# Feed-forward low parts moved from GpSimd to VectorE in a two-layer windowed-attention kernel

**Profile.** How to read it: one execution, slowest core, us unless ns; L and a number is a source line. 1 busy time by engine, 2 the same in 40 slices (tenths; PEclk the granted TensorE clock), 3 DMA queues, 4 the chain that set the end, 5 groups by cost and what they waited for, 6 DMA issues and landing times. The chain is left out here.

```text
span 1824.3 us, 35020 instructions
## 1 busy us (share of the span) xinstructions
PE 1638.1 (90%) x11012; PEld 882.0 (48%) x11128; DVE 1272.1 (70%) x2814; ACT 1110.1 (61%) x2406; POOL 588.0 (32%) x791
## 2 busy tenths in 40 slices
PE   3569999969999999999999999999999999778996
PEld 2534444425445454454554545545455454434665
DVE  8744454356867869678686786867868678439996
ACT  4824343446767667676676667766677567437773
POOL 0537575603314234142341423414224142310000
PEclk9889999989999999999999999999999999899998
DMA  3741313150221312213132321221211212410200
GB/s 102 203 134 53 105 52 99 48 124 20 55 46 23 69 23 46 46 23 69 23 82 58 83 64 23 46 46 34 58 28 41 46 34 74 82 35 23 69 25 35
DMA packets 77302, 107.13 MB, mean 59 GB/s; under 512 B 10856, under 2 KB 52920, under 8 KB 76984
## 3 DMA queue, kind: packets, MB, share of 16 engines
q1 hardware_dynamic: 75064, 102.16, 22.1%
q0 software_dynamic: 2176, 4.19, 1.3%
HBM read 57.70 MB, written 14.90 MB: 40 GB/s over the span
## 5 line engine op out<-in xcount | busy, mean ns | idle before, releaser
L2114 POOL TENSOR_SCALAR norm_work<-norm_work,inv_sums 128x256 f32<-128x256 f32 x512 | 257.4, 515 | 222.1 <-DVE inv_sums L1787 221.3
L2006 ACT ACTIVATE norm_work<-masked,neg_top 128x256 f32<-128x256 f32 x512 | 255.1, 500 | 87.7 <-DVE neg_top L1779 76.7
L2122 POOL TENSOR_TENSOR wide<-hidden,wide 128x512 bf16<-128x512 f32 x80 | 108.4, 1355 | 559.9 <-ACT wide L2050 559.9
L1779 DVE CUSTOM_DVE_ANT_0 masked<-banks,mask 128x256 f32<-128x256 f32 x496 | 188.2, 419 | 20.4 <-PE banks L1478 13.4
L1496 PE MATMUL banks<-ident,norm_work 128*128 128x128 f32 x1024 | 154.6, 283 | 25.3 <-POOL norm_work L2114 15.9
L100 PE MATMUL banks<-oT,layer_parts 128*128 128x512 bf16 x448 | 170.8, 381 | 0.8
L99 PE MATMUL banks<-oT,layer_parts 128*128 128x512 bf16 x432 | 164.7, 381 | 5.4 <-issue 2.1
L98 PE MATMUL banks<-oT,layer_parts 128*128 128x512 bf16 x432 | 165.0, 382 | 3.9 <-DVE oT L1852 3.9
L1496 PEld LDWEIGHTS banks<-ident,norm_work 128*128 128x128 f32 x1024 | 110.9, 141 | 76.5 <-POOL norm_work L2114 29.5
L1512 PE MATMUL banks<-wide,V 128*64 128x128 f32 x2048 | 140.1, 279 | 0.0
L1704 DVE TENSOR_TENSOR with_cos<-raw,rope 128x1024 f32<-128x1024 f32 x64 | 92.5, 1446 | 58.9 <-ACT raw L1966 58.9
(11 more groups left out here) (332 smaller groups left out, 3554.0 us busy)
## 6 DMA issues: line engine op xcount, KB each, us to landing
halves_swapped<-raw SPq DMA_DIRECT2D x256, 128.0 KB, 2.3
rope<-in_rope SPq DMA_DIRECT2D x64, 256.0 KB, 4.6
late<-in_weights SPq DMA_DIRECT2D x16, 523.0 KB, 5.3
next_layer<-late SPq DMA_DIRECT2D x16, 261.5 KB, 3.9
tk_x<-in_x SPq DMA_DIRECT2D x8, 512.0 KB, 4.4
layer_parts<-lags SPq DMA_DIRECT2D x8, 512.0 KB, 7.9
gate_branch<-ACC SPq DMA_DIRECT2D x8, 512.0 KB, 3.2
end_loads<-in_x SPq DMA_DIRECT2D x8, 512.0 KB, 3.9
```

The lines of the kernel that those rows point to most:

```text
L1779: v.tensor_tensor_reduce(masked(u, e), ps[:, bank, at:at + 2 * WINDOW], mask_first[:, :] if first and w == 0 else mask[:, :], 1.0, -MASKED ...
L2006: f(probs[:, u % (DEEP + 1), e, :], masked(u, e), ACT.Exp, scale=-1.0, bias=neg_top[:, u % DEEP, e:e + 1], accum_out=sums[:, w, h:h + 1]). ...
L2114: g.tensor_scalar(probs[:, u % (DEEP + 1), e, :], probs[:, u % (DEEP + 1), e, :], inv_sums[:, w, 2 * p + e:2 * p + e + 1], 1.0, ALU.mult, ...
L2122: g.tensor_tensor(hh[:, LO, j, :], hidden[:, j % 2, :], hh[:, HI, j, :], ALU.subtract)\
```

**Old kernel.**

- time, median of 3 (us): 1829.37 (1825.07 to 1830.98)
- profiled execution, its own time (us): 1826.03
- its span (us), granted clock: 1824.3, 0.974
- PE busy: 1638.1 us, 90%
- DVE busy: 1272.1 us, 70%
- ACT busy: 1110.1 us, 61%
- POOL busy: 588.0 us, 32%
- POOL's low parts (80 of them): 108.4 us, 1355 ns each

**Task.**

```python
def _layer(x, wqkv, qs, ksc, wo, lg, lb, w1, b1, w2, b2):
    h = shift_token(x)
    q, k, v = split(h @ wqkv)                    # 8 heads of 64
    q, k = rotary_xpos(l2norm(q) * qs, l2norm(k) * ksc)
    o = local_attention(q, k, v)                 # window 128, looks one window back
    x = x + o @ wo
    h = layernorm(shift_token(x)) * lg + lb
    a, g = jnp.split(h @ w1 + b1, 2, axis=-1)    # 682 columns each
    h = a * jax.nn.gelu(g, approximate=False)
    return x + h @ w2 + b2
```

**Patch.** The five low parts of a turn's full tiles are computed by DVE, with the same operation, and POOL's `split_hidden` is gone. Each stands in DVE's list one operation or more behind its `hidden_tile`, so that ACT can make the high part meanwhile. The wait of tile j for the low part of tile j-2 stays, now for DVE's own earlier work.

```diff
@@ queries_and_keys_and_feed_forward(n)
                 with_cosines(n + 1, 2)
                 hidden_tile(n, 0)
                 with_sines(n + 1, 2)
+                low_part(n, 0)
                 with_cosines(n + 1, 3)
                 hidden_tile(n, 1)
                 rotate(n + 1, 2)
+                low_part(n, 1)
                 hidden_tile(n, 2)
                 with_sines(n + 1, 3)
+                low_part(n, 2)
                 hidden_tile(n, 3)
                 scale_unit(n + 1, 2)
+                low_part(n, 3)
                 rotate(n + 1, 3)
                 hidden_tile(n, 4)
                 last_hidden_tile(n)
+                low_part(n, 4)
                 scale_unit(n + 1, 3)
                 last_low_part(n)
@@ DVE
+            def low_part(n, j):
+                now(dve, hh_hi, n, j + 1)
+                v.tensor_tensor(hh[:, LO, j, :], hidden[:, j % 2, :], hh[:, HI, j, :], ALU.subtract).then_inc(hh_lo.sem, 1)
@@ transform, the last turn
                     for j in range(FFT - 1):
                         hidden_tile(n, j)
+                        if j >= 1:
+                            low_part(n, j - 1)
                     last_hidden_tile(n)
+                    low_part(n, FFT - 2)
                     last_low_part(n)
@@ POOL
-            def split_hidden(n):
-
-                for j in range(FFT - 1):
-                    now(pool, hh_hi, n, j + 1)
-                    g.tensor_tensor(hh[:, LO, j, :], hidden[:, j % 2, :], hh[:, HI, j, :], ALU.subtract)\
-                        .then_inc(hh_lo.sem, 1)
@@ turn
-                split_hidden(n)
```

**After the run.** Run time went up by 0.58%.

The changed kernel takes 1838.28 us (median of 6, 1836.01 to 1841.29) against 1826.21 us for the kernel before in the same comparison (1824.73 to 1830.98): a ratio of 1.0058, 95% interval 1.0046 to 1.0071. The ratios in this document are the estimates that belong to these intervals and not quotients of the medians, which would be 1.0066 here. Its profiled execution has a span of 1834.2 us at a granted clock of 0.973.

A forecast was written before the change was run, and what follows sets the result against it. TensorE was taken to bound the feed-forward part. Waits of 0.4 us at the second scores and 0.3 us in the attention's chain, 0.7 us in each of 15 turns, add 10 us: 1838 us, range 1827 to 1848 us.

The forecast's parts named there:

- That TensorE is the pace there and POOL is not on the path: Feed-forward part of a turn: TensorE issues without a gap and bounds the kernel; POOL's low parts are off its path.
- That the sixteenth turn, with VectorE mostly idle, does not move: Fifteen turns have VectorE's rotary work woven into the feed-forward; the sixteenth has not and should keep its time.
- What goes: VectorE's three rotary operations lose the stretch from POOL's low parts: about 31 us in all, 2.1 us a turn.
- What comes: Five low parts on VectorE, each holding its queue some 0.65 us: 3.3 us a turn.
- discount: VectorE's net lateness at the last scale of the keys, 1.2 us, put at 1.0 us as first waits absorb part.
- The keys against the second scores: Second scores need the last keys' scale, 1.0 us late against 0.64 us of slack: TensorE waits some 0.4 us.
- The later masks: Next attention's masks start 1.0 us later; its first units' chain leaves TensorE little slack: another 0.3 us.
- That the two waits add: TensorE's 0.4 us at the second scores plus 0.3 us in the attention's chain: 0.7 us in each of 15 turns.
- The other side, 1822 us: VectorE comes out earlier, TensorE's waits on the attention's chain shrink 0.5 us a turn; faster by over 0.3%: chance 0.12.
- The forecast of 1838 us: Whole kernel: 10 us lost over 15 turns, range 1827 to 1848 us; slower by over 0.3%: chance 0.58.

**Why the prediction was right.**

The main cause of the 0.58% is that VectorE, which was full in the woven feed-forward, comes out of it about 0.9 us later in each of fifteen turns, while TensorE has only 0.50 us of slack at the next chunk's second scores, which need the last scale of the keys, and about 0.2 us at a later place, where it turns the third unit's attention weights over and needs VectorE's copy of the first unit's; TensorE loses 0.7 us a turn, 10.5 us in all. The numbers that show it: a spare pass of 0.60 us a turn on VectorE in the kernel before, with everything else left, alone costs 0.31% (0.20 to 0.41), and with one of the five low parts (0.60 us of VectorE) taken back to POOL no loss is left (ratio 0.9999, 0.9988 to 1.0010).

- **That TensorE is the pace there and POOL is not on the path.** Right. POOL lost 108 us of work and the kernel got slower; with three of the low parts on POOL again VectorE was 0.46 us earlier than in the kernel before, and the time stayed (1.0005).
- **That the sixteenth turn, with VectorE mostly idle, does not move.** Right: from its first hidden tile to the end of the run it is 232.7 us before and after.
- **What goes: 31 us of stretch of the rotary passes, 2.1 us a turn.** Right: the three groups went from 265.1 to 233.6 us, 31.5 us.
- **What comes: five low parts at 0.65 us, 3.3 us a turn.** Right in kind, somewhat too large: each holds the queue for 0.60 us, 3.0 us in all. So VectorE's net lateness is 0.9 us, where 1.2 us by the sum and 1.0 us by a discount had been put. The discount was for early waits that would take some up; in the turn looked at the stretch of 0.97, 0.30 and 0.85 us against 3.0 us gives 0.88 us without it, so the 1.0 us came near by an excess and a discount that nearly cancelled.
- **The keys against the second scores: 0.64 us of slack, 0.4 us of wait.** The wait was there, 0.39 us, but its two terms were both too large. The lateness is 0.90 and not 1.0 us; and the 0.64 us between the end of the scale and the scores hold 0.14 us that the hand-over takes, which leaves 0.50 us of slack. With 0.64 us the wait would have been 0.26 us. With the keys' scale moved ahead of the fifth low part the wait was gone, though the time was not.
- **The later masks: another 0.3 us.** The size was right, 0.28 us, but no row had been worked out for it, so that is luck in part, and the step was named too loosely. It had been put on the chain of mask, exponential, division and turning. What PE waits for is VectorE's own queue further on: the turning of the third unit needs VectorE's copy of the first unit's turned weights, which stands behind the masks and the addition of the result. With the keys' wait removed the trace names that copy, 0.45 us of idle time.
- **That the two waits add, 0.4 and 0.3 us.** Their sum was right, the picture was not: both pay off one lateness, and whoever removes only the first finds it all at the second (with the keys' scale early the ratio was still 1.0060). What a turn loses is the larger of two numbers, the lateness of the keys less 0.50 us and the lateness of that copy less about 0.2 us. In the change the second is the larger, 0.67 us. With the last tile's low part moved behind the first masks the copy was only 0.40 us late and the keys as late as with the change; the first was then the larger, and the turn lost 0.39 us.
- **The other side, 1822 us.** It needed TensorE's waits in the attention to shrink when VectorE is early. They did not: with VectorE early by 0.46 us, it waited 0.40 us for TensorE's last down-product ahead of that same copy.
- **The forecast of 1838 us.** That it meets the measured 1838.28 us within 0.3 us is luck. Its 10 us stand on a kernel before of 1828 us, where 1826.21 us was measured beside the changed kernel; the two medians lie 12.1 us apart, the two profiled spans 9.9 us, and the fifteen turns account for 10.5 us.

**What to carry to other kernels.**

Before work is moved to an engine that is full in a stage, look for each point at which the pacing engine next needs something from it, and write down the slack of each, and take off what the hand-over itself needs (here 0.14 us of 0.64 us). In this kernel the cost was the largest of lateness less slack over these points, not a matter of the engine's share of the span and not a sum of costs found one by one. A pass that stretches another engine's pass gives that time back when it is moved, but only the stretched ones do: here the two low parts that stretched most (0.97 and 0.85 us) were worth moving for VectorE's sake (0.60 us each), and the one beside a pass that reads PSUM was not. And where the pacing engine already set the time, making the other engine 0.46 us earlier bought nothing.

**What the runs showed of the hardware.**

POOL's low parts and VectorE's passes with two inputs from SBUF do not slow each other by a share, they take turns. From the kernel before, VectorE's timeline:

```profile
851.45 1.52 DVE L1710 TENSOR_TENSOR halves_swapped<-halves_swapped,rope 128x1024 f32<-128x1024 f32 x1
...
854.68 2.06 DVE L1716 TENSOR_TENSOR with_cos<-with_cos,halves_swapped 128x1024 f32<-128x1024 f32 x1
```

and POOL's:

```profile
850.47 1.41 POOL L2122 TENSOR_TENSOR wide<-hidden,wide 128x512 bf16<-128x512 f32 x1 [2.48 <-ACT wide L2050]
852.27 1.72 POOL L2122 TENSOR_TENSOR wide<-hidden,wide 128x512 bf16<-128x512 f32 x1 [0.38 <-ACT wide L2050]
854.50 1.16 POOL L2122 TENSOR_TENSOR wide<-hidden,wide 128x512 bf16<-128x512 f32 x1 [0.52 <-ACT wide L2050]
```

The first VectorE pass shown ends at 852.97, which is 1.09 us behind the end of POOL's first shown (851.88); the second ends at 856.74, 1.08 us behind the end of POOL's third (855.66). The stretched pass of 2.18 us in the same turn ends 1.07 us behind the end of its POOL pass (847.99). Three overlaps of different length, and each time VectorE needs nearly its whole 1.22 us once POOL is done. It holds the other way too: POOL's second begins at 852.27 under VectorE's pass, takes 1.72 us instead of 1.16 us, and ends 1.02 us behind that pass. The Trainium skill, page SBUF — State Buffer, section SBUF: two separate sides, states that VectorE and GpSimd share one pair of SBUF ports as an exclusive lock for a whole instruction, and that VectorE wants it, against a GpSimd operation that reads SBUF, for an operation with two SBUF inputs; the numbers above agree. So does the last scale of the keys, which has one of its inputs in PSUM: at 858.21, beside a POOL pass that began at 858.14, it takes 1.23 us, against 1.22 us without one.
